# Max aggregation and expert gathers of a graph network: weighings spread out, runs turned first, empty places skipped

**Trace summary.** The page is one execution under the profiler, slowest core; times in us unless marked ns, Lnnn a source line. Parts: engine busy times, 40 slices in busy tenths (PEclk is TensorE's granted clock), DMA queues, the critical chain, the costliest instruction groups (busy, mean ns, idle before and its releaser), DMA issues.

```text
span 884.6 us, 13869 instructions
## 1 busy us (share of the span) xinstructions
PE 726.4 (82%) x5123; PEld 524.4 (59%) x5123; DVE 454.2 (51%) x1082; ACT 171.9 (19%) x384; POOL 224.2 (25%) x237
## 2 busy tenths in 40 slices
PE   2365977998999958999988788876798699999881
PEld 1254676787888735999954556643465245555441
DVE  7345878847557473311116256688747633333323
ACT  0310132222410002333311021111211012222110
POOL 4000000000000001233310777777120134444310
PEclk9998979999999976999999999998899889999996
DMA  3450020000000025899827256665419679999962
GB/s 105 96 175 1 2 95 1 2 1 1 1 2 1 2 99 195 272 320 318 295 90 264 82 140 187 173 178 156 139 26 411 211 254 402 402 404 402 403 264 89
DMA packets 82274, 147.33 MB, mean 167 GB/s; under 512 B 10413, under 2 KB 54989, under 8 KB 82195
## 3 DMA queue, kind: packets, MB, share of 16 engines
q1 hardware_dynamic: 67622, 115.08, 36.7%
q0 software_dynamic: 11408, 28.34, 11.2%
q10 hardware_dynamic: 3165, 2.88, 0.9%
HBM read 128.25 MB, written 21.47 MB: 169 GB/s over the span
## 4 chain that ended last, share of the span: by engine, by line
PE 60%; DVE 15%; DMA 10%; issue 3%; SPq 1%; POOL 1%; ACT 1%; DVEq 1%; POOLq 0%; ACTq 0%
PE ps L1259 6%; PE ps L1273 5%; PE ps L1582 5%; PE ps L1054 5%; PE ps L1420 5%; PE ps L1605 5%; PE ps L1081 4%; PE ps L909 4%; PE ps L865 3%; DVE arena L2664 2%; DMA arena<-in_L_ffn_W_dram 2%; DMA xn_rows<-xn_weights 2%; DVE arena L1870 2%; DMA yab<-in_L_ffn_W_dram 2%; PE ps L1027 2%
## 5 line engine op out<-in xcount | busy, mean ns | idle before, releaser
L747 POOL DMA_INDIRECT big<-xn_rows,spots x46 | 45.4, 988 | 407.2 <-DVE spots L2286 320.7
L1081 PE MATMUL ps<-big 125*128 125x144 bf16 x825 | 90.6, 236 | 15.2 <-issue 9.1
L1870 DVE TENSOR_TENSOR arena<-arena,ps 125x400 f32 x110 | 58.0, 527 | 81.9 <-PE ps L1083 69.0
L1081 PEld LDWEIGHTS ps<-big 125*128 125x128 bf16 x825 | 81.8, 104 | 20.5 <-issue 10.4
L1083 PE MATMUL ps<-big 125*128 125x64 bf16 x825 | 88.6, 200 | 1.8 <-issue 1.8
L1083 PEld LDWEIGHTS ps<-big 125*128 125x128 bf16 x825 | 79.7, 102 | 7.9 <-issue 4.9
L1870 DVE TENSOR_TENSOR big<-ps,b1cols 128x512 f32<-128x512 f32 x32 | 22.1, 692 | 103.6 <-PE ps L1591 103.6
L2664 DVE TENSOR_TENSOR_SCAN arena<-arena,ps 128x512 f32<-128x512 bf16 (+1 forms) x41 | 51.6, 1258 | 40.1 <-PE ps L1438 31.5
L1420 PE MATMUL ps<-arena,kept 125*128 125x512 bf16 (+1 forms) x225 | 56.3, 410 | 17.6 <-DVE arena L2664 16.2
L811 POOL DMA_INDIRECT mixw<-btab,srcs x56 | 55.8, 996 | 48.7 <-DMA btab<-yab 32.0
L865 PE MATMUL ps<-zerob 128*128 128x512 bf16 x243 | 59.6, 400 | 2.7 <-issue 2.2
(11 more groups left out here) (410 smaller groups left out, 1224.9 us busy)
## 6 DMA issues: line engine op xcount, KB each, us to landing
arena<-in_L_ffn_W_dram SPq DMA_DIRECT2D x56, 1024.0 KB, 11.2
arena<-in_L_ffn_W_dram POOLq DMA_DIRECT2D x12, 1024.0 KB, 6.5
rtab<-arena SPq DMA_DIRECT2D x40, 256.0 KB, 3.6
arena<-new_node SPq DMA_DIRECT2D x40, 128.0 KB, 3.2
rows<-in_L_ffn_W_dram SPq DMA_DIRECT2D x4, 1024.0 KB
mixw<-in_L_ffn_W_dram SPq DMA_DIRECT2D x4, 1024.0 KB, 19.5
turned<-in_L_ffn_W_dram SPq DMA_DIRECT2D x4, 1024.0 KB, 19.9
yab<-in_L_ffn_W_dram SPq DMA_DIRECT2D x4, 1024.0 KB
```

The lines of the kernel that those rows point to most:

```text
L747: pool.indirect_dma_start(dst, None, xn_rows[n].ap(), bass.IndirectOffsetOnAxis(ap=spots[:, col:col + 1], axis=0)).then_inc(sem_, 16)
L1081: pe.matmul(psflat[:, at:at + K2 * WIN], ohs[:, s, u, t * TP:t * TP + 128], pieces[:, 0:K2 * WIN], start=first and t % 2 == 0, stop=False, ...
L1870: return v.tensor_tensor(out, p, q, op)
```

**Timings so far.**

| what | value |
|---|---|
| time, median of 3 (lowest to highest) | 884.73 us (883.24 to 886.98) |
| profiled execution, its own time | 886.27 us |
| its span | 884.6 us |
| busy PE / DVE / ACT / POOL | 726.4 / 454.2 / 171.9 / 224.2 us |
| scans of the max stage (L2664), 41 | 51.6 us busy, 40.1 us idle before |
| one-hot products of messages (L1420), 225 | 56.3 us busy, 17.6 us idle before |
| gathers of expert rows (L747), 46 | 45.4 us busy |

**Computes.**

```python
msg = bases[src]                                    # bases = node @ W_bases, 128 wide
agg_sym = segment_sum(msg * sym_w[:, None], dst)
agg_sum = segment_sum(msg, dst)
agg_max = segment_max(msg, dst)
aggregated = stack([agg_sym, agg_sum, agg_max], axis=1).reshape(n, 12, 32)
h = einsum('nhk,nkf->nhf', weightings, aggregated).reshape(n, 256) + conv_bias
...
# experts of layer 1: 64 experts, top 2 (layer 0: 8 experts, top 2, hidden 1024, gelu)
topk_logits, topk_idx = top_k(xf @ Wr + br, 2)
for e in range(64):
    y = relu(xf @ W1[e] + b1[e]) @ W2[e] + b2[e]    # 256 -> 512 -> 256
    out = out + combine[:, e:e + 1] * y
```

**Patch.** Three parts. The eight weighing steps of the sums go to blocks 6, 8, 11, 18, 22, 26, 30 and 34. In each block from the second on, PE turns the finished runs before it makes the messages, not after. Expert gathers beyond the first into each buffer (the first 2 of layer 0, the first 4 of layer 1) take their row numbers from `goes` with a bound, so that an empty place is not fetched and its buffer row keeps what it held; in layer 1 the wait for `goes` comes ahead of the fifth gather.

```diff
+        WEIGH_AT = (6, 8, 11, 18, 22, 26, 30, 34)
...
+            def gather_held(dst, n, col, sem_):
+                pool.indirect_dma_start(dst, None, xn_rows[n].ap(),
+                                        bass.IndirectOffsetOnAxis(ap=goes[:, col:col + 1], axis=0),
+                                        bounds_check=2 * N - 1, oob_is_err=False).then_inc(sem_, 16)
...
-                        gather_rows(fx[:, b % 2, :], 0, b, fx_loaded[b % 2])
+                        (gather_rows if b < 2 else gather_held)(fx[:, b % 2, :], 0, b, fx_loaded[b % 2])
...
-                gather_rows(xe[s % 4], 1, s, xe_loaded[s % 4])
                 if s == 4:
                     pool.wait_ge(spots_out, 4)
+                (gather_rows if s < 4 else gather_held)(xe[s % 4], 1, s, xe_loaded[s % 4])
...
                 for b in range(NMB):
-                    messages(b)
                     if b >= 2:
                         turn_runs(b - 2)
+                    messages(b)
...
-                    if b in range(23, 39, 2):
-                        weigh((b - 23) // 2, (b - 23) // 2 + 1)
+                    if b in WEIGH_AT:
+                        weigh(WEIGH_AT.index(b), WEIGH_AT.index(b) + 1)
```

**Forecast.** The prediction took DVE and PE handing blocks to each other in the max stage, and saturated DMA engines in the second expert layer, as limits: 884.7 - 5 (weighings) - 5 - 0.5 (gathers) = 874 us, range 864 to 883.

**After the run.** Change in run time: +0.69%.

The changed kernel took 891.31 us in the median (888.96 to 893.24) beside 884.67 us for the kernel before in the same comparison: a ratio of 1.0069, with a 95% interval of 1.0047 to 1.009. The forecast was 874 us.

The account below looks back on a forecast made before the run.

Parts of the forecast that it names:

- The turned order: Max stage: turning runs ahead of messages gives nothing of its own, as both wait for the same scan; 0 us.
- The early weighings: Max stage, blocks 6 to 22: PE's attention products hide the five moved weighings; 2 us taken off for those on one-hot blocks.
- The relief of the late blocks: Late max stage: five weighings moved out take 14.5 us of DVE work away, half counted as path, 7 us.
- the collision that I feared: Max stage: weighings now fall on one-hot blocks 6, 18 and 30; 2 us taken off the gain.
- The expert gathers: Expert layers: rows for empty places left out save 5 us in the second layer, 0.5 us in the first.
- The other side that was named: Early max stage: weighings beside one-hots stop PE, its clock falls, gathers save nothing; 890 us; slower by over 0.5%: 0.08.

**Why the prediction was wrong.**

**The outcome.** The change is 6.6 us slower, since two of its three parts hold up the pipeline of the max stage early on, and cost 5.6 us (the turned order) and 5.5 us (the moved weighings, net) when built alone, while the third gives only 4.8 us back. The stage from first to last scan grew from 152.9 to 162.3 us.

**The turned order was called neutral, and that is the first step that failed.** The argument was that turning a block and making messages wait for the same scan, and that the scan of the new block waits for both. But turning has a second wait, for ACT to have copied the runs out of the same bank two blocks earlier. ACT takes its work in order, and in two places the copy is behind attention work that itself waits for DVE: the exponentials of the keys, and the root of the spread. Messages placed behind the turning inherit that wait. The order alone kept PE waiting for ACT for 6.3 and 3.5 us, and the kernel took 892.29 us beside 886.66. With messages first in just those two blocks, 9 and 18, and the turning first in all others, it took 883.99 us beside 886.98: that pins the loss on these two places. It also shows that turning first is worth 3.0 us elsewhere (ratio 0.9960, interval 0.9938 to 0.9982), so "gives nothing" was wrong in that direction as well; by which wait it gains is not shown.

**The early weighings were priced at 2 us and cost 10, and that is the second step that failed.** The step was that the attention products of PE hide DVE work in blocks 6 to 22. They don't, as each of those products is answered by DVE (bias added, maxima taken) before PE may go on, and DVE does that in order behind the weighing: in one place PE stood 3.1 us in the middle of the attention's products for it, and 5.1 us in another, where the kernel before had 0.4. All eight weighings moved gave 892.14 us beside 886.66; with only the three late ones done, and the five early ones left out, 882.53 us beside 886.98. The difference of the two differences is 10.0 us for five weighings of 2.9 us each, some 7 to 13 us by their intervals. Between the first and the last scan it is 13.0 us (158.8 and 145.8 us), so in the max stage nearly all of the 14.5 us of DVE lay on the path.

**The relief of the late blocks was priced at 7 us; 4.5 us were measured.** The intervals of the ratio, 0.9918 to 0.9964, put it between 3.2 and 7.3 us. In the max stage it was 7.1 us (from first to last scan 145.8 us for 152.9), so counting half of the DVE time as path was right there; behind the last scan a part was lost again, 72.9 us for 71.3 to the second expert layer, with the stores of the runs in the chain that ended last. Moving the weighings doesn't pay, since a microsecond of DVE early costs more than one late is worth.

**Why the early loss isn't caught up later.** The late blocks take their own time, whenever they start. The scan of block 23 starts 95.1 us after the first scan in the kernel before, 108.1 us with all eight weighings moved, and 94.8 us with the five early ones left out; from it to the last scan it is 57.8, 50.7 and 50.9 us. So the late part got 7 us shorter and the early part 13 us longer. GpSimd's gathers of message rows shift along. There are 104, 0.94 us each and 0.30 us between two in the median case, and GpSimd runs at most four gathered blocks ahead of the messages. When these are late, it stands: with all eight moved 7.2 us where the kernel before had 1.0. The gathers ran from 487.2 to 631.8 us there and from 487.6 to 622.9 before, 9.3 us more, and from 587.8 to 631.8 us the chain that ended last was only them and the issue time between them. That looks like a limit of its own, but no run shows that it cost anything more: with the early five left out the last gather started at 621.7 us, the chain went over PE's products and DVE, and the late stretch was as long.

**It was not the collision that I feared.** The prediction took its 2 us for early weighings that fall on blocks with a one-hot set, and named 6, 18 and 30, of which 30 is a late one. With these three moved one block on, off those sets, the eight cost 7.1 us and not 5.5.

**The expert gathers were right in mechanism and size.** 5 us were forecast from 2.5 MB of rows for empty places in the second expert layer, where the DMA engines are saturated, and 0.5 us in the first; the gathers alone brought 4.8 us (ratio 0.9944), 4.5 us of it between the first product of the second expert layer and the end. GpSimd's queue moved 3.05 MB less, where 2.5 + 0.45 were counted. The DMA engines moved 401 GB/s from 740 to 820 us as before (402), and 291 for 351 GB/s from 820 to 860 us: the weights took the freed time, and the transfers tailed off sooner.

**The sum.** Forecast: -5 (weighings), 0 (order), -5.5 (gathers). Measured alone: +5.5, +5.6, -4.8. The other side that was named had the right place, a stop of PE early in the max stage, and almost the right time, 890 us; the granted clock did fall there, to 0.83 from 0.94 between 560 and 590 us. But it tied the stop to the one-hot blocks and had the gathers save nothing; neither was so. Its near hit is a sum that came out, not its mechanism.

**What to carry to other kernels.**

Before two steps of an in-order engine change places, list every semaphore that each waits for, and look at what else stands in the queue of the engine that gives it: a wait that came last nowhere becomes the path once other work is put behind it. Idle time of an engine beside another's products is room only if those products don't need that engine's answer, so look for the second engine's part of the "busy elsewhere" work. And compare two kernels block by block, by the distance of the same instruction from the start of the stage: here a late part 7 us shorter hid behind an early part 13 us longer, and the chain that ended last named a third engine for which no run shows a cost of its own.

**What the runs showed of the hardware.**

**Leaving rows out took bytes away, but no packets.** With the empty places left out, and nothing else changed, the software queue has 11408 packets as before, and 25.29 MB for 28.34; the packets under 512 B went from 10413 to 11137. The gain is in bytes. An issue of such a gather on GpSimd took no less time, 1022 ns in the median for 976.

**GpSimd's gathers are slower beside some DVE work.** Their usual 0.94 us became 2.59 us in this place of the timeline with the weighings alone moved:

```profile
612.70 2.04 DVE L2438 TENSOR_SCALAR arena<-arena,nodeid 125x1024 bf16<-125x1024 f16 x5
...
614.38 2.59 POOL L812 DMA_INDIRECT kept<-btab,srcs  x1 [0.30 <-issue]
614.66 1.48 DVE L1871 TENSOR_TENSOR arena<-xn_weights,big 125x1280 f32<-125x1280 f32 x1
616.18 1.49 DVE L1871 TENSOR_TENSOR yab<-yab,arena 125x1280 f32<-125x1280 f32 x1
```

The gather ends half-way through the second of two weighing operations, each of which reads two operands from SBUF. In all the kernels here every gather of message rows that took over 1.35 us lies across such a pair, and it ends 0.78 to 0.79 us after the second operation began, however early it started beside the first: it seems to stand still until then. With all eight weighings moved six gathers are that long, and the 104 were busy for 107.6 us; with the five early ones left out two are, and it is 103.1 us. The kernel before has 104.8 us, so this made some 3 of the 9.3 us by which the gathers' stretch grew. The Trainium skill, in "GPSIMD Engine Reference", section 1, Specifications, has GpSimd's SBUF interface shared with VectorE, with contention when a DVE instruction has two SBUF inputs or runs in a two-port mode. The trace agrees: 2.59 us for 0.94 beside such a pair.
